# First attention of an audio-tower kernel: Q and K projected in three blocks of 128 rows ahead of all scores, scores of three units at once, and the high and low splits handed to other engines

## The chip, the cores and the metric

The kernel runs on the 8 cores of one Trainium2 chip. Every core computes one of the 8 batch elements and runs the same program; the cores exchange nothing. The metric is the device time of the slowest core in microseconds (us). PE is TensorE, DVE VectorE, ACT ScalarE, POOL GpSimd, SP SyncE.

## The reference, cut to what matters

Three stages follow one another: a windowed attention that shrinks 1024 tokens to 256, a Mamba-like block, and a mixture-of-experts feed-forward block with an attention inside. The change is in the first attention, with a small reordering in the attention of the last block.

```python
# B = 8 (one per core), N = 1024 tokens, C = 192, 12 heads of 16, nw = 4 windows of L = 256 keys
qkv = (x @ qkv_w.T + qkv_b).reshape(B, L, nw, 3, HEADS, HEAD_DIM)
q, k, v = ...                                  # per head and window
q = q.reshape(B, HEADS, nw, 4, L // 4, HEAD_DIM).max(axis=3)      # 64 queries for each window
logits = einsum('bhwqd,bhwkd->bhwqk', q, k) * HEAD_DIM ** -0.5
o = einsum('bhwqk,bhwkd->bhwqd', softmax(logits), v)
h = o @ proj_w.T + proj_b
# then: layer norm, state-space block, router, gated feed-forward with 12-head attention over 256 tokens
```

## The kernel before

All engines are programmed by hand: each has its own list of instructions, written out in order in one file, and waits on semaphores (`pe.wait_ge(k_low, 2)`). There is no scheduler, so an instruction that waits holds back everything behind it on its engine.

**Splits.** A product of two 32-bit arrays is made as several passes of a faster format: each array is split into a high part (a copy rounded to the format, `xah`, `wah`, `xbhl`, `wbh`) and a low part (array minus high part, `xal`, `wal`, `wbl`). A projection of one block of output rows and 512 tokens (`tb` 0 or 1) takes five matmuls: high by high, low by high, high by low and two on the last 64 input channels, where high and low parts are stacked. High parts are made by ACT and POOL, low parts by DVE and, for V's weights, POOL.

**Projections.** Q and K have 192 output rows each. They are made in halves of 96 rows (`HC`), so for both token blocks there are 8 blocks of 5 matmuls. Of these 40 matmuls 30 stand ahead of the scores; the last 10 (Q of token block 1) stand behind the first scores. Behind the projections, K gets its bias and is split (`high_k` on ACT, `low_k` on DVE, into `khl`); Q is pooled over 4 tokens (`pool_q`, DVE), gets bias and scale (`scale_q`, DVE), and is masked and split by even and odd head (`high_q` on ACT, `low_q` on DVE, into `qmhl`).

**Units.** The attention has 12 units, 3 for each of 4 windows; unit n covers two pairs of heads. Each unit passes through: scores (PE, 6 matmuls on 32 rows of the array, into one of four banks), `unit_max` (DVE), `unit_exp` (ACT, two instructions), `turn` (PE, 4 transposes), `unit_copy` (out of PSUM, by DVE for n % 3 == 2, else by ACT), `pv1` (PE, products with V). Units come in pairs (`score_pair`), whose matmuls lie on different rows of the array. V is projected in four pieces between units (`values`, 10 matmuls each). After each window DVE reads the sums (`read_heads`), divides and turns them (`normalise1`), and after the fourth PE multiplies by the output weights (L536).

**Order.** All orders are written out: PE has turn(n), then the next pair of scores when n is odd, then pv1(n - 1); ACT has `unit_exp(n + 2)` and then `unit_copy(n)`.

Of the kernel before, what the change touches and what calls it, by code (L numbers as in the profile page):

```python
# [13 lines left out]
F32 = mybir.dt.float32  # L14
# [35 lines left out]
HEADS = [2 * pair + e for j in range(GP) for pair in (j, j + GP) for e in range(2)]  # L50
# [18 lines left out]
def audio_tower(nc, xa_d, xb_d, wa_d, wb_d, cols_d, rows_d, wo_d, wina_d, winb_d, wout_d, wr_d, w1a_d, w1b_d,  # L69
                w2_d, tri_d, out):  # L70
    with ExitStack() as ctx:
# [14 lines left out]
        SC1, TR1, OB1 = (0, 1, 2, 5), (4, 3), (7, 6)  # L86
        VB = (7, 6, 7, 0)
        K1B, Q1B = (4, 3), (7, 6)
# [9 lines left out]
        WARM_CHOICE, WARM_TURNED = 6, 4  # L98
# [35 lines left out]
        def row(name):  # L134
# [3 lines left out]

        va = sb("va", [128, N // 128, H, 32])
# [41 lines left out]
            ("khl", [HC, 2, 2, N], F32R), ("qp", [HC, 2, 2, L // 2], F32), ("qmhl", [HC, 2, 2, 2, L], F32R),  # L181
# [40 lines left out]
        w_high, w_low, x_high, x_low = sem("w_high"), sem("w_low"), sem("x_high"), sem("x_low")  # L222
        wk_high, wk_low, warm = sem("wk_high"), sem("wk_low"), sem("warm")
        wv_high, wv_low = sem("wv_high"), sem("wv_low")
        bv_done = sem("bv_done")
        k_done, k_high, k_low = sem("k_done"), sem("k_high"), sem("k_low")
        q_done, q_pooled, q_scaled = sem("q_done"), sem("q_pooled"), sem("q_scaled")
# [56 lines left out]
        DIRECT3 = 2  # L284
        Q_PARTS, K_PARTS = (0, 1, 0), (0, 0, 1)
# [4 lines left out]
        def score_bank(n):  # L290

            return SC1[n % 4] if n < U else SC[n % 3]
# [26 lines left out]
        def _(sp):  # L319
# [4 lines left out]
            sp.dma_start(cols[:], cols_d).then_inc(cols_in, 16)  # L324
# [25 lines left out]
            for j in range(GP):  # L350
                stack_q(sp, qst3, q3m, 0, j, qk3_stacked[j])
                stack_q(sp, qst3, q3m, 2, j, qk3_stacked[j])
                if j == 0:
# [12 lines left out]
        QK3_STACKED, QK3_STACKED_P = (16 * 5, 16 * 4, 16 * 4), (16, 16 * 2, 16 * 2)  # L366

        @block.tensor
        def _(pe):


            def qk_by_high(bank, at, tb):

                c, n, o = slice(at, at + HC), slice(tb * 512, (tb + 1) * 512), ps[0:HC, bank, :]
                pe.wait_ge(x_high, 2 * tb + 1)
                nc.tensor.matmul(o, wah[:, c], xah[:, n], start=True, stop=False)  # L376
                nc.tensor.matmul(o, wal[:, c], xah[:, n], start=False, stop=False)

            def qk_by_low(bank, at, tb):
                c, n, o = slice(at, at + HC), slice(tb * 512, (tb + 1) * 512), ps[0:HC, bank, :]  # L380
                pe.wait_ge(x_low, 2 * tb + 1)
                nc.tensor.matmul(o, wah[:, c], xal[:, n], start=False, stop=False)
                pe.wait_ge(x_low, 2 * tb + 2)
                nc.tensor.matmul(o, wbl[:, c], xbhl[:, n], start=False, stop=False)
                return nc.tensor.matmul(o, wbh[:, c], xbhl[:, n], start=False, stop=True)
# [8 lines left out]

            def k_high_passes(bank, tb, half):

                c, n, o = slice(C + half * HC, C + (half + 1) * HC), slice(tb * 512, (tb + 1) * 512), ps[0:HC, bank, :]
                nc.tensor.matmul(o, wah[:, c], xah[:, n], start=True, stop=False)
                nc.tensor.matmul(o, wah[:, c], xal[:, n], start=False, stop=False)
                nc.tensor.matmul(o, wbh[:, c], xbhl[:, n], start=False, stop=False)  # L400

            def k_low_passes(bank, tb, half):
                c, n, o = slice(C + half * HC, C + (half + 1) * HC), slice(tb * 512, (tb + 1) * 512), ps[0:HC, bank, :]
                nc.tensor.matmul(o, wal[:, c], xah[:, n], start=False, stop=False)
                return nc.tensor.matmul(o, wbl[:, c], xbhl[:, n], start=False, stop=True)

            def project_k(bank, tb, half):
                qk_by_high(bank, C + half * HC, tb)
                qk_by_low(bank, C + half * HC, tb).then_inc(k_done, 1)

            def project_q(banks, tb, halves):
                for half in halves:
                    qk_by_high(banks[half], half * HC, tb)
                for half in halves:
                    qk_by_low(banks[half], half * HC, tb).then_inc(q_done, 1)
# [11 lines left out]
            def score_pair(p):  # L427

                units = (2 * p, 2 * p + 1)
                if p >= 2:  # L430
                    pe.wait_ge(exp_done, 2 * p - 2)
                for i in range(2):
                    for q, k in ((0, 0), (1, 0), (0, 1)):
                        for n in units:
                            w, r = divmod(n, GP)
                            at = slice(32 * r, 32 * r + 32)
                            mine = slice(w % 2 * 2 * QW, (w % 2 + 1) * 2 * QW)
                            last = nc.tensor.matmul(ps[:, score_bank(n), i * 256:(i + 1) * 256],  # L438
# [1218 lines left out]
```

## Time and profile before

| | us |
|---|---|
| median of 3 runs (lowest, highest) | 117.95 (117.38, 118.69) |
| the profiled execution, own time | 118.06 |
| its span on the slowest core (core 4) | 116.2 |
| spans of the eight cores | 112.0 to 116.2 |

Busy on core 4, share of the span: PE 89%, PE weight loads 66%, DVE 62%, ACT 53%, POOL 43%. The profile was taken on core 4, the others can be asked as well. The time around the span is 118.06 - 116.2 = 1.86 us. A share of busy time is a mean over stages with different limits, so the stages are read one by one from the timeline.

### The profile page before, as it was taken

The page shows a single profiled execution, that of the slowest core. Times are in us where ns is not written, and L with a number is a line of the kernel's source. Part 1 is how long each engine was busy: PE and PEld are TensorE (multiplying, and loading weights), DVE is VectorE, ACT ScalarE, POOL GpSimd, SP SyncE. Part 2 cuts the span into 40 slices and gives each one's busy share as a digit, 9 for nine tenths or more (in the row PEclk, how much of TensorE's full clock was granted, in tenths as well). Part 3 has the DMA queues.
Part 4 walks back from the last instruction along what each step waited for, and adds up shares of the span by engine and source line. Part 5 has one row for each costly group of instructions (what it writes and reads, how often), then busy time and mean ns, then how long its engine had stood idle before and what let it go on. Part 6 is the DMA issues. An engine that isn't in the chain of part 4 may idle for free.

```text
span 116.2 us, 2481 instructions; the slowest of 8 cores (112.0 to 116.2 us)
## 1 busy us (share of the span) xinstructions
PE 103.5 (89%) x938; PEld 77.1 (66%) x941; DVE 72.6 (62%) x186; ACT 61.1 (53%) x137; POOL 50.1 (43%) x78
## 2 busy tenths in 40 slices
PE   5959939999999888979999999889999998999870
PEld 2326618787787667659966875454589987687460
DVE  0227888668682875876978733667553448597552
ACT  0533084867657871065997230530374299899400
POOL 8303919999994000430722002560588986000000
PEclk9999997699999999996899999999999999999999
DMA  2989999981230000000000000000006981000002
GB/s 92 136 203 298 231 217 233 398 349 60 57 67 3 8 0 0 0 0 6 0 0 3 0 0 6 0 0 0 0 6 133 228 210 41 6 0 0 0 0 68
DMA packets 4489, 8.88 MB, mean 76 GB/s; under 512 B 973, under 2 KB 2509, under 8 KB 4350
## 3 DMA queue, kind: packets, MB, share of 16 engines
q1 hardware_dynamic: 3486, 7.72, 25.5%
q10 hardware_dynamic: 800, 0.56, 2.0%
q0 software_dynamic: 192, 0.46, 1.6%
q8 instruction: 7, 0.11, 0.4%
q14 instruction: 4, 0.03, 0.1%
HBM read 6.42 MB, written 0.20 MB: 57 GB/s over the span
## 4 chain that ended last, share of the span: by engine, by line
PE 63%; DVE 15%; DMA 6%; ACT 6%; issue 3%; POOL 2%; ACTq 1%; DVEq 0%
PE ps L448 10%; DMA wb<-in_wb_dram 6%; PE ps L748 5%; PE ps L438 5%; PE ps L810 4%; PE ps L601 3%; PE ps L468 3%; PE ps L390 3%; PE ps L799 3%; PE ps L673 2%; PE ps L776 2%; PE ps L536 2%; DVE beats L1185 2%; PE ps L647 1%; PE ps L814 1%
## 5 line engine op out<-in xcount | busy, mean ns | idle before, releaser
L1298 ACT ACTIVATE prob<-ps,nmax 128x256 f32<-128x256 f32 x48 | 19.6, 479 | 4.9 <-DVE nmax L924 4.8
L924 DVE TENSOR_REDUCE nmax<-ps 128x2 f32<-128x512 f32 x24 | 15.8, 681 | 8.8 <-PE ps L438 4.2
L390 PE MATMUL ps<-onesb 128*128 128x512 bf16 (+1 forms) x62 | 16.0, 408 | 1.5 <-POOL onesb L1450 1.3
L448 PE MATMUL ps<-tri,prob 128*128 128x128 f32 x96 | 15.7, 288 | 0.5 <-ACT prob L1298 0.5
L448 PEld LDWEIGHTS ps<-tri,prob 128*128 128x128 f32 x96 | 10.8, 144 | 3.3 <-ACT prob L1298 1.7
L390 PEld LDWEIGHTS ps<-onesb 128*128 128x128 bf16 x65 | 6.4, 105 | 8.5 <-issue 2.5
L438 PE MATMUL ps<-khl,qmhl 32*128 32x256 f32 x72 | 5.7, 294 | 2.0 <-DVE khl L884 2.0
L438 PEld LDWEIGHTS ps<-khl,qmhl 32*128 32x128 f32 x72 | 4.6, 184 | 3.1 <-issue 2.9
L1514 POOL TENSOR_TENSOR rs<-vv,mhalf 128x2 f32<-128x2 f32 (+1 forms) x5 | 3.2, 646 | 7.4 <-DVE vv L1011 7.3
L1555 POOL TENSOR_TENSOR w<-w 128x576 f32<-128x576 f32 x3 | 4.2, 1413 | 4.2 <-DVE yhat L1200 4.2
L468 PE MATMUL ps<-probT,va 128*32 128x64 f32 x192 | 5.2, 225 | 0.8 <-DVE probT L933 0.8
L1309 ACT ACTIVATE probT<-ps 128x512 f32<-128x512 f32 x8 | 4.8, 603 | 1.1 <-PE ps L448 1.1
L1072 DVE SCALAR_TENSOR_TENSOR acc<-ps,cols,acc 128x253 f32<-128x253 f32 (+2 forms) x12 | 5.2, 475 | 0.2
L810 PE MATMUL ps<-w 128*128 128x192 f32 x24 | 5.3, 330 | 0.0
L1530 POOL TENSOR_TENSOR a<-a,tri 128x768 f32<-128x768 f32 x2 | 2.9, 1472 | 5.4 <-DVE a L1093 5.4
L468 PEld LDWEIGHTS ps<-probT,va 128*32 128x32 f32 x192 | 3.2, 109 | 2.6 <-DVE probT L933 1.2
L776 PE MATMUL ps<-kst,qst 96*128 96x256 f32 x20 | 4.9, 328 | 0.0
L1538 POOL TENSOR_TENSOR rt<-ms,mhalf 128x2 f32<-128x2 f32 x1 | 0.7, 716 | 8.2 <-DVE ms L1139 8.2
L810 PEld LDWEIGHTS ps<-w 128*128 128x128 f32 x24 | 3.8, 190 | 0.4 <-issue 0.4
L376 PE MATMUL ps<-xah,wah 128*96 128x512 f32 x6 | 2.9, 484 | 1.2 <-ACT xah L1267 1.2
L1279 ACT ACTIVATE qmhl<-qp,cols 96x256 fp32r<-96x256 f32 x4 | 1.8, 501 | 3.9 <-DVE qp L899 3.9
L1437 ACT ACTIVATE w<-ps 128x512 f32<-128x512 f32 x3 | 1.8, 598 | 3.8 <-PE ps L748 3.8
(276 smaller groups left out, 281.0 us busy)
## 6 DMA issues: line engine op xcount, KB each, us to landing
w<-in_w_dram SPq DMA_DIRECT2D x1, 1728.0 KB, 18.1
qst<-q3m SPq DMA_DIRECT2D x7, 128.0 KB, 3.4
w<-in_w1a_dram SPq DMA_DIRECT2D x1, 672.0 KB, 14.6
xa<-in_xa_dram SPq DMA_DIRECT2D x2, 256.0 KB, 5.1
rows<-in_rows_dram SPq DMA_DIRECT2D x1, 486.0 KB, 12.3
wina<-in_wina_dram SPq DMA_DIRECT2D x1, 451.0 KB, 7.6
winb<-in_winb_dram SPq DMA_DIRECT2D x2, 225.5 KB, 9.5
w<-in_w1b_dram SPq DMA_DIRECT2D x1, 341.2 KB
```

Source lines behind the costliest of these rows:

```text
L390: nc.tensor.matmul(ps[:, bank, 0:n], onesb[:, 0:128], onesb[:, 0:n], start=True, stop=True)
L438: last = nc.tensor.matmul(ps[:, score_bank(n), i * 256:(i + 1) * 256], qmhl[at, q, w // 2, i, mine], khl[at, k, i, w * KW:(w + 1) * KW], s ...
L448: last = nc.tensor.transpose(ps[:, turn_bank(n), kc * 256 + i * 128:kc * 256 + (i + 1) * 128], prob[:, n % 3, i * 256 + kc * 128:i * 256 + ...
L468: last = nc.tensor.matmul(ps[32 * j:32 * j + 32, OB1[w % 2], r * QW:(r + 1) * QW], va[:, 2 * w + kc, HEADS[4 * r + j], :], probT[:, n % 3, ...
L748: last = nc.tensor.matmul(o, w[:, at:at + m], y[:], start=(i == 0), stop=(i == len(PARTS1) - 1))
L776: last = nc.tensor.matmul(ps[:, SC[(U + n) % 3], i * 256:(i + 1) * 256], qst3[:, pair, e * L + i * 128:e * L + (i + 1) * 128], kst3[:, pai ...
L810: nc.tensor.matmul(ps[:, FB, t * C:(t + 1) * C], y2T[:, j, t * 128:(t + 1) * 128], w2[:, 0, j, :], start=False, stop=False)
L924: nc.vector.tensor_reduce(nmax[:, n % 4, :], ps[:, score_bank(n), :].rearrange("p (a n) -> p a n", a=2), AX.X, ALU.max, negate=True).then_ ...
L1072: nc.vector.scalar_tensor_tensor(acc[:, c, late:L], ps[:, XB[i], 0:L - late], col("cw", c * TAPS + k), acc[:, c, late:L], ALU.mult, ALU.ad ...
L1298: last = nc.scalar.activation(prob[:, n % 3, i * 256:(i + 1) * 256], ps[:, score_bank(n), i * 256:(i + 1) * 256], ACT.Exp, bias=nmax[:, n ...
L1309: nc.scalar.activation(probT[:, n % 3, :], ps[:, turn_bank(n), :], ACT.Copy).then_inc(pt_a, 1)
L1555: last = nc.gpsimd.tensor_tensor(w2[:, 0, j:j + 3], w2[:, 0, j:j + 3], w2[:, 1, j:j + 3], ALU.add)
```

## The change

Q and K are projected in three blocks of 128 output rows: the first 128 rows of Q (head), the first 128 of K (key), and a tail block with the last 64 rows of K and the last 64 of Q. That is 6 blocks of 5 matmuls for both token blocks, and all six stand ahead of the scores, followed by two matmuls whose result is not used (`WARM_SCORES`). The scores of a window's three units are issued together (`score_triple`, 18 matmuls, with a wait between the first and second half of each unit). The weights are loaded in pieces of 128, 192 and 64 columns, part of them now by SP. ACT makes the high part of K's weights in place of POOL. POOL makes the low parts of the second token block of x in place of DVE. The query's scale moves into the masks (`hms`), the bias is one addition over both parts (`bias_q`), and ACT first builds a table of biases (`qkb`). DVE takes `read_heads1` and `finish_heads1` apart and puts instructions of the next units between them. In the last block `hidden3(2)` stands ahead of `direct_scores3`, and the heads and their stacking come in another order.

```diff
+        HEADB, TAILB, KEYB = (2, 7), (1, 3), (0, 4)
...
+                if tb == 0:
+                    sp.dma_start(wb[:, 128:320], wb_d[:, C:2 * C]).then_inc(wk_in, 16)
+                    sp.dma_start(wb[:, 320:384], wb_d[:, 128:C]).then_inc(wk_in, 16)
+                    sp.dma_start(cols[:], cols_d).then_inc(cols_in, 16)
...
+            def score_triple(w):
+                units = range(3 * w, 3 * w + 3)
+                if w:
+                    pe.wait_ge(exp_done, 3 * w - 1)
                 for i in range(2):
+                    if i:
+                        pe.wait_ge(half_done, w + 1)
...
-            project_q((2, 3), 0, (0, 1))
+            project_first()
             pe.wait_ge(wk_high, 2)
-            k_high_passes(0, 0, 0)
-            k_high_passes(1, 0, 1)
+            high_passes(KEYB[0], 0, KEY_COLS)
+            high_passes(TAILB[0], 0, TAIL_COLS)
             pe.wait_ge(wk_low, 2)
...
+            project(KEYB[1], 1, KEY_COLS)
+            project(TAILB[1], 1, TAIL_COLS)
+            project(HEADB[1], 1, HEAD_COLS)
+            keep_warm(5, WARM_SCORES)
             pe.wait_ge(q_low, 2)
             pe.wait_ge(k_low, 2)
-            score_pair(0)
-            score_pair(1)
-            project_q(Q1B, 1, (0,))
+            score_triple(0)
+            pe.wait_ge(wv_low, 2)
+            values(0, 0)
+            values(0, 1)
...
                 if n < 2:
                     pe.wait_ge(k_low, n + 3)
+                    pe.wait_ge(q_pooled, n + 2)
...
-                if n % 2 and n + 3 < U:
-                    score_pair((n + 3) // 2)
+                if n % 3 == 1 and n + 2 < U:
+                    score_triple(n // 3 + 1)
...
-            hidden3(0)
-            hidden3(1)
+            for k in range(3):
+                hidden3(k)
...
+            for n in range(4, U):
+                if n % 3 == 1:
+                    if n + 3 < U:
+                        unit_max(n + 2)
+                        unit_max(n + 3)
+                    read_heads1(n // 3 - 1)
+                if n % 3 == 2:
+                    unit_copy(n)
+                    if n + 3 < U:
+                        unit_max(n + 3)
+                    finish_heads1(n // 3 - 1)
+            read_heads1(W - 1)
+            finish_heads1(W - 1)
...
+            n = slice(512, 1024)
+            pool.wait_ge(x_high, 3)
+            nc.gpsimd.tensor_tensor(xal[:, n], xa[:, n], xah[:, n].bitcast(F32), ALU.subtract).then_inc(x_low1, 1)
```

**Place 1.** PE, from the last projection ahead of the scores to the second turn. Names are output<-inputs, `khl` and `qmhl` are the split K and Q, L376 to L385 (before) and L394 to L404 (changed) are projections, L390 and L425 (changed) matmuls without use, L448 and L464 turns. Before:

```order
L385 MATMUL ps<-xbhl,wbh 96x512
L438 MATMUL ps<-khl,qmhl 128x256 [waits k_low,q_low]
L438 MATMUL ps<-khl,qmhl 128x256 x23
L376 MATMUL ps<-xah,wah 96x512 [waits x_high]
L377 MATMUL ps<-xah,wal 96x512
L382 MATMUL ps<-xal,wah 96x512 [waits x_low]
L448 MATMUL ps<-tri,prob 128x128 [waits k_low,exp_done,tri_in]
L448 MATMUL ps<-tri,prob 128x128 x3
L421 MATMUL ps<-wah,xah 128x192 [waits q_pooled,wv_low]
```

In the changed kernel:

```order
L404 MATMUL ps<-xbhl,wbl 128x512
L425 MATMUL ps<-onesb 128x512 x2
L453 MATMUL ps<-khl,qmhl 128x256 [waits k_low,q_low]
L453 MATMUL ps<-khl,qmhl 128x256 x8
L453 MATMUL ps<-khl,qmhl 128x256 [waits half_done]
L434 MATMUL ps<-wah,xah 128x192 [waits wv_low]
L435 MATMUL ps<-wal,xah 128x192
L464 MATMUL ps<-tri,prob 128x128 [waits k_low,q_pooled,exp_done,tri_in]
L464 MATMUL ps<-tri,prob 128x128 x3
L464 MATMUL ps<-tri,prob 128x128 [waits q_pooled,k_low,exp_done]
```

The projections that stood around the first turn are gone from there; one piece of V (L434 to L438) stands ahead of the first turn, and the second turn follows the first directly and waits for pooled Q.

**Place 2.** DVE, the end of the first attention; `probT` is the copy of a turned unit, `otA` and `oT` the outputs being read, divided and turned. Before:

```order
L933 COPY probT<-ps 128x512 [waits pv_done,t_done]
L944 STREAM_TRANSPOSE otA<-ps 128x192 [waits pv_done]
L949 RECIPROCAL rsum<-otA 128x6 [waits o_read]
L951 TENSOR_TENSOR otA<-otA,rsum 128x6x16 [waits o_step]
L957 STREAM_TRANSPOSE oT<-otA 128x192 [waits o_step]
L992 TENSOR_TENSOR bo<-rows,ps 128x192 [waits rows_in,bv_done]
```

In the changed kernel:

```order
L946 COPY probT<-ps 128x512 [waits pv_done,t_done]
L962 RECIPROCAL rsum<-otA 128x6 [waits o_read]
L964 TENSOR_TENSOR otA<-otA,rsum 128x6x16 [waits o_step]
L970 STREAM_TRANSPOSE oT<-otA 128x192 [waits o_step]
L957 STREAM_TRANSPOSE otA<-ps 128x192 [waits pv_done]
```

Between the last copy and the last read of the outputs there now stand the three instructions that finish the window before.

## Rows read from the trace of the kernel before

**Rows 1.** Spans and mean granted TensorE clock of cores 3 and 4.

```profile
core 3: 112.1 us, clock 1.000
core 4: 116.2 us, clock 0.971
```

**Rows 2.** Timeline of core 4, start: start us, us, instruction, idle before it.

```profile
9.73 0.34 POOL L1459 CAST wah<-wa 128x192 fp32r<-128x192 f32 x1 [5.67 <-DMA wb<-in_wb_dram]
...
10.20 0.63 ACT L1267 ACTIVATE xah<-xa 128x512 fp32r<-128x512 f32 x1 [1.79 <-DMA xb<-in_xb_dram]
...
11.21 0.56 POOL L1464 CAST wah<-wa 128x192 fp32r<-128x192 f32 x1 [0.84 <-DMA wb<-in_wb_dram]
...
11.59 0.72 DVE L877 TENSOR_TENSOR xbhl<-xb,xbhl 64x512 fp32r<-64x512 f32 x1
...
17.40 1.79 PE L438 MATMUL ps<-khl,qmhl 32*128 32x256 f32 x24 [1.97 <-DVE khl L884]
```

**Rows 3.** Chain that ended last, core 4: start us, us, what; one matmul, groups.

```profile
22.60 0.23 PE ps L377
...
25.06 0.91 PE ps L438 x12
...
26.25 0.12 PE ps L422
...
27.27 0.36 PE ps L468 x16
27.63 0.59 PE ps L448 x4
...
45.10 2.22 PE ps L536 x12
...
89.18 1.62 PE ps L787 x12
...
94.67 0.33 PE ps L810 x2
```

**Rows 4.** Groups by form, POOL, core 4: subtractions; count, then busy us, mean ns.

```profile
L1485 POOL TENSOR_TENSOR winal<-wina,winah 128x448 fp32r<-128x448 f32 x2 | 2.3, 1142 | 0.2
...
L1467 POOL TENSOR_TENSOR wal<-wa,wah 128x192 fp32r<-128x192 f32 x1 | 0.6, 592 | 0.1
```

**Rows 5.** Core 4, window 17.4 to 24 us: busy by engine, PEclk, DMA share, GB/s.

```profile
17.40:24.00 6.60, 6.60 (x44) 5.24 (x45) 4.86 (x8) 4.20 (x10) 6.09 (x8) 0.74 1.05 332
```

**Rows 6.** Timeline of core 3, first scores and what follows them.

```profile
15.56 1.66 PE L438 MATMUL ps<-khl,qmhl 32*128 32x256 f32 x24 [1.11 <-DVE khl L884]
...
17.29 0.84 ACT L1298 ACTIVATE prob<-ps,nmax 128x256 f32<-128x256 f32 x2 [2.17 <-DVE nmax L924]
18.02 0.68 ACT L1273 ACTIVATE khl<-ps,cols 96x512 fp32r<-96x512 f32 x1
...
18.73 0.75 DVE L884 SCALAR_TENSOR_TENSOR khl<-ps,cols,khl 96x512 fp32r<-96x512 f32 x1 [0.28 <-ACT khl L1273]
19.40 0.68 DVE L892 TENSOR_REDUCE qp<-ps 96x128 f32<-96x512 f32 x1
```

**Rows 7.** Timeline of core 3, end of the first attention.

```profile
39.27 0.69 DVE L933 COPY probT<-ps 128x512 f32<-128x512 f32 x1
40.51 0.38 DVE L944 STREAM_TRANSPOSE otA<-ps 128x192 f32<-128x192 f32 x1 [0.55 <-PE ps L468]
40.93 0.19 DVE L949 RECIPROCAL rsum<-otA 128x6 f32<-128x6 f32 x1
...
42.02 0.59 PE L536 MATMUL ps<-wo,oT 128*128 128x192 f32 x2 [0.19 <-DVE oT L957]
```

**Rows 8.** Timeline of core 4, third attention, ahead of its first turn.

```profile
94.14 2.30 ACT L1298 ACTIVATE prob<-ps,nmax 128x256 f32<-128x256 f32 x6
...
95.03 0.66 PE L448 MATMUL ps<-tri,prob 128*128 128x128 f32 x4
```

**Rows 9.** Waits on core 4 up to 46 us: us in total, times, longest.

```profile
POOL aneg L1510 <- ACT small L1338: 5.9, 1, 5.9
```

More of the change, by code:

```diff
@@ L49 @@
 SCALE = float(D) ** -0.5
-HEADS = [2 * pair + e for j in range(GP) for pair in (j, j + GP) for e in range(2)]
+HEADS = [2 * pair + e for pair in (0, 4, 1, 5, 2, 3) for e in range(2)]
 EPS5, EPS6 = 1e-5, 1e-6
@@ L288, in by_vector, with scores_of @@
             return n % 3 == 2 if n < U else n % 3 == 0
-        def score_bank(n):
-            return SC1[n % 4] if n < U else SC[n % 3]
+        HEAD_AT, TAIL_AT, KEY_AT = (1, 6), (3, 5), (2, 4)
+        PAIR_AT = [divmod(32 * p, 128) for p in range(PAIRS)]
+        ROWS_OF = (slice(0, 128), slice(0, 64))
+        UNIT_PAIRS = ((0, 4), (1, 5), (2, 3))
+        def scores_of(n):
+            bank = SC1[n % 4] if n < U else SC[n % 3]
+            return ps[:, bank, :].rearrange("p (a n) -> p a n", a=2)
         def turn_bank(n):
@@ L349, in _ @@
             sp.wait_ge(q3_high, 4)
-            for j in range(GP):
+            for j in STACK_ORDER:
                 stack_q(sp, qst3, q3m, 0, j, qk3_stacked[j])
                 stack_q(sp, qst3, q3m, 2, j, qk3_stacked[j])
-                if j == 0:
+                if j == STACK_ORDER[0]:
                     sp.wait_ge(q3_low, 4)
@@ L375, in qk_by_high @@
                 pe.wait_ge(x_high, 2 * tb + 1)
[L376 to L385, printed above, removed]
+                nc.tensor.matmul(o, wh, xah[:, n], start=True, stop=False)
@@ new lines, in high_passes, with low_passes @@
+                pe.wait_ge(x_low1 if tb else x_low, 1)
+                nc.tensor.matmul(o, wh, xal[:, n], start=False, stop=False)
+                pe.wait_ge(x_low1 if tb else x_low, 2)
+                nc.tensor.matmul(o, wb_, xbhl[:, n], start=False, stop=False)
+            def low_passes(bank, tb, c):
+                n, o = slice(tb * 512, (tb + 1) * 512), ps[:, bank, :]
+                wl, wb_ = wal[:, c], wbl[:, c]
+                nc.tensor.matmul(o, wl, xah[:, n], start=False, stop=False)
+                nc.tensor.matmul(o, wb_, xbhl[:, n], start=False, stop=True).then_inc(proj_done, 1)
@@ new lines, in project_first @@
+            def project_first():
+                o, c = ps[:, HEADB[0], :], HEAD_COLS
+                pe.wait_ge(x_high, 1)
+                nc.tensor.matmul(o, wah[:, c], xah[:, 0:512], start=True, stop=False)
+                nc.tensor.matmul(o, wal[:, c], xah[:, 0:512], start=False, stop=False)
+                pe.wait_ge(x_low, 1)
+                nc.tensor.matmul(o, wah[:, c], xal[:, 0:512], start=False, stop=False)
+                pe.wait_ge(x_low, 2)
+                nc.tensor.matmul(o, wbl[:, c], xbhl[:, 0:512], start=False, stop=False)
+                nc.tensor.matmul(o, wbh[:, c], xbhl[:, 0:512], start=False, stop=True).then_inc(proj_done, 1)
@@ L387, in keep_warm, with project @@
+            def project(bank, tb, c):
+                high_passes(bank, tb, c)
+                low_passes(bank, tb, c)
             def keep_warm(bank, count, n=512):
@@ L393, in _ @@
             keep_warm(7, WARM_START)
[L395 to L415, printed above, removed]
             def values(k, i):
@@ L820, in _ @@
             direct_scores3(1)
-            hidden3(2)
             for t in range(T2):
@@ L972, in _ @@
             unit_max(1)
+            low_k(1, 1)
+            pool_q(1, 1)
             unit_max(2)
-            low_k(1, 1)
             pool_q(1, 0)
             unit_max(3)
-            pool_q(1, 1)
-            scale_q(1, 0)
-            scale_q(1, 1)
+            bias_q(1)
+            unit_max(4)
+            unit_copy(2)
             low_q(1, 0)
             low_q(1, 1)
-            for n in range(U):
-                unit_copy(n)
-                if n % 2 and n + 3 < U:
-                    unit_max(n + 3)
-                    unit_max(n + 4)
-                if n in (4, 7, 10):
-                    normalise1((n - 4) // 3)
-            normalise1(W - 1)
+            unit_max(5)
+            for n in range(4, U):
[11 more added lines that the diff above has]
+            finish_heads1(W - 1)
             dve.wait_ge(bv_done, 1)
@@ L1328, in _ @@
             unit_copy(1)
+            unit_exp(3)
+            high_q(1)
             unit_exp(4)
@@ L1558, in _ @@
             pool.wait_ge(k3_high, 2)
-            for j in range(GP):
+            for j in STACK_ORDER:
                 stack_k(pool, kst3, k3m, 1, j, qk3_stacked_p[j])
-                if j:
+                if j != STACK_ORDER[0]:
                     pool.wait_ge(q3_low, 4)
```

208 lines of the change are left out of this document (111 added, 97 removed).

## The prediction

> **What bounds the kernel now.** I read the spans of the cores first. The slowest, core 4, is 4.1 us behind core 3 [rows 1], so a part of the time is what single cores suffer. Two causes show: the landing of the inputs, and the clock. In the window from 17.4 to 24 us PE was granted 0.74 of full speed on core 4 [rows 5], while core 3 had all of it in its whole span [rows 1]; the mean 0.74 is a mixture of the full level, 2.4 GHz, and of half of it, 1.2 GHz. PE had stood idle for 1.97 us ahead of its scores on core 4 and 1.11 us on core 3 [rows 2, 6].
>
> Next the start, in the timeline of core 4. The second half of x is there at 10.20 (ACT begins its high part), K's weights at 9.73. From then on DVE has one split after the other to make, and PE begins the scores at 17.40 after waiting 1.97 us for the last of them, K's low parts (L884) [rows 2]. So ahead of the scores DVE sets the pace.
>
> Last the units. On core 3, with the full clock, the stretch from the first score to the first output product lasts 42.02 - 15.56 = 26.46 us [rows 6, 7], and PE is nearly always busy in it: 10 projections of 0.23 (2.3), 6 pairs of scores of 0.91 (5.5), 40 matmuls of V at 0.11 to 0.12 (4.5), 12 turns of 0.59 (7.1) and, up to the last turn, 10 products of 0.36 (3.6) [rows 3]. That is 23.0 of the 39.27 - 15.56 = 23.7 us to DVE's last copy [rows 6, 7], so PE stands still for about 0.7 us there. After the copy come 2.75 us to L536.
>
> **The change part by part.** *Projections.* 8 blocks of 5 become 6 of 5, ten matmuls fewer, 2.3 us of PE. I cost a matmul at 0.23 though it has 128 stationary columns and not 96: V's matmuls have 128 and follow one another at 0.12 [rows 3], so the load fits under 0.23. The ten that go are those behind the first scores: the 30 ahead stay 30.
>
> *Start of the scores.* DVE is relieved of the second block's low parts (0.72 for one, two of them [rows 2]), and of a part of pooling and scaling, and is no longer last. POOL now makes those low parts. It takes 1.14 us for 448 columns and 0.59 for 192 [rows 4]; by the straight line through both, 512 columns take 1.28. From ACT's start at 10.20: high part 0.63, two subtractions of 1.28 with small gaps, to 13.5. Only then can PE make the third of the key block's five passes: 3 x 0.23, then tail and head, 10 x 0.23, then two unused matmuls, 0.46, which makes 17.0. The other road to the scores (PE's tail block at 12.2, bias table on ACT, pooled Q, four low parts on DVE at 0.4 to 0.7 each) ends at about 15.8 by the same way of counting and is hidden. So the scores can start 0.4 earlier than at 17.40. Against that x's second half has to wait for more: SP sends parts of K's weights and the columns ahead of it. The bytes ahead of it on both queues hardly grow (20 KB), but 384 short rows are new. If they cost nothing, the half lands as now. At the other end they cost as much as rows of V's weights: 256 of those arrived between 10.20 and 11.21 [rows 2], so 384 could cost 1.5 us. Most of the bytes only change place, so I take 0.3. Start of the scores: 0.1 earlier, between 0.4 earlier and 1.1 later.
>
> Here a page bears on it: the Trainium skill, "DMA: Bandwidth & Descriptors", section Specifications, gives 512 bytes as the least size at which a transfer reaches line rate. The tail's rows have 256 bytes, the columns 164. No row here separates that cost; by the page the upper end would be the likelier one, and the scores would start later than now.
>
> *Triples.* A pair, 12 matmuls on two row groups, takes 0.91; 12 matmuls on one row group take 1.62 (L787) [rows 3]. So two groups run beside each other. If a third one adds its own issue time, 18 matmuls take 1.35; if it runs wholly beside the others, about 1.0; the added wait between the halves costs part of that. I take 1.35, between 1.0 and 1.6. Four of them, 5.4, replace six pairs, 5.5: nothing gained in PE's own time. The Trainium skill, "TensorEngine Tiling (Array Packing)", Key Properties, says that different tiles can load and multiply in parallel; by that the 1.0 would be right, and the four triples would save 1.4 us.
>
> *What fills PE while softmax runs.* I follow the waits of the changed order from the first score (time 0) with durations of [rows 3, 6, 7]. Scores end at 1.35, V's first piece at 2.47. DVE's maximum starts at 1.45 and takes 0.69, exp 0.84, so the first turn starts at 3.07: PE idle 0.6. The second turn needs pooled Q out of its bank, and this sits behind other work: ACT makes the tail's high part only after the first exp (2.91 to 3.6), then DVE the low part (0.7) and the pooling (0.68), to 5.0. PE idle 1.4. Before, the ten projections filled just these gaps; what they cost in PE time they gave back as cover. On ACT, `unit_exp(n + 2)` stands ahead of `unit_copy(n)`. With triples, exps 5 and 9 hang on late maxima (5 behind Q's low parts, 9 on the triple that PE issues only after turn 7), and copies 3 and 7, long ready, stand behind them: PE idle 0.5 to 0.75 ahead of the product of unit 3, 0.1 at unit 7, 0.4 at unit 9, and 0.1 to 0.3 at the triple 2 and at V's third piece. Sum of new idle time: 3.1 to 3.6. PE's work to the last copy is 20.7. The last copy therefore starts at 23.8 to 24.25, where it was at 23.7: later by 0.1 to 0.5.
>
> *The tail.* From the copy to L536 were 2.75 us. Now finish of window 2 stands between copy and last read on DVE: 0.6 until DVE is free, 1.1 for the three instructions (40.93 to 42.0 for the same ones), then read and finish, 1.5 [rows 7]: 3.2. That is 0.45 more. Stage: 0.5 to 1.0 longer, I take 0.75.
>
> *Last block.* `hidden3(2)` ahead brings ACT's exps (94.14 [rows 8]) forward by about 1.6, the time of the matmuls that now stand behind it [rows 3]. But PE's own queue ahead of the first turn (95.03 [rows 8]) lasts until 94.67 + 0.33 = 95.0 [rows 3], so at most 0.1 is gained. The stacks arrive in time now and are asked for later: nothing. POOL's queue behind its new work, the splits of later weights, comes 2 x 1.28 later, less what its two casts for K took; at its end POOL had waited 5.9 us for ACT (L1510) [rows 9], which covers it. Without that cover up to 2 us would be late.
>
> Sum on the profiled execution: 118.06 - 0.1 + 0.75 - 0.1 = 118.6. It stands 0.1 above the median, so I forecast 118.5 against 117.95, 0.5% slower.
>
> **The rivals.** *Faster.* The triples run at 1.0 (four times 0.35, 1.4 us) and the slowest core loses its low clock. On core 4 the stretch of the units took 45.10 - 17.40 = 27.70 [rows 2, 3], on core 3 26.46; the difference of 1.2 is the low clock [rows 5]. For it: PE now works up to the scores without the 1.97 us pause. Against it: two pauses, 0.6 and 1.4, follow within 2.5 us. With one of both the time is 117.1 to 117.3, with both 115.9. It decides when the idle time behind the first scores is under about 1 us. Chance of more than 1% faster: 0.25.
>
> *Slower.* The second half of x lands 1.5 us late through the short rows, and PE, in order, stands with everything behind it on POOL's low parts. Then scores start 1.1 us later and the time is 118.06 + 1.1 + 0.75 - 0.1 = 119.8. It decides from a landing 1 us later. For it: K's low parts no longer set the start, so each delay of x goes straight into the scores. Chance: 0.28.
>
> *The change does not do what it says,* in that scores do not start earlier and ten matmuls fewer save nothing; that is my forecast's own ground, with 118.5.
>
> **How the numbers follow.** Within 1% (1.2 us, about what a measurement of this kernel can tell from no change): 0.47. The range takes triples at 1.0 and the start at its best, 118.5 - 1.4 - 0.3 with part of the clock, 116.2; and the late landing, 119.9. More than 1.9 us of gain needs both parts of the first rival.
>
> **What would show it.** Right: projections end 0.5 us or less ahead of the first scores; POOL's two subtractions of 1.3 us stand in front of PE's third key pass; PE idle 0.6 and 1.4 around the first turn; ACT's copy 7 right behind exp 9 though its turn was done; last copy to L536 3.2 us. Wrong: a triple near 1.0, no pause ahead of the second turn, or the full clock on all cores between 17 and 24 us.

## The result, and the profile after

The changed kernel takes 120.68 us (median of 21 runs, 118.62 to 122.19) against 118.53 us for the kernel before, run beside it (21 runs, 116.79 to 119.95). The ratio is 1.0171, with a 95% interval from 1.0134 to 1.0207: slower by 1.3 to 2.1%, where I had said 0.5% and a range up to 119.9. Medians here are of all runs and ratios of the fast ones alone (in slow ones cores lag at a lower clock); the profiled executions of the changed kernel, `tail_early_warm`, `hidden_ahead`, `head_behind` and `before_ahead` were slow ones, so I read all traces core by core.

The first view is the spans of all cores, of the changed kernel (span in us, mean granted clock).

```profile
core 0: 115.1 us, clock 0.985
core 1: 116.9 us, clock 0.971
core 2: 119.3 us, clock 0.943
core 3: 115.6 us, clock 0.966
core 4: 116.4 us, clock 0.971
core 5: 116.3 us, clock 0.964
core 6: 117.3 us, clock 0.956
core 7: 116.5 us, clock 0.969
```

Before, core 3 had needed 112.1 us with all of its clock, and core 4 116.2 [rows 1]. Now no core has all of it, and the quickest, core 0, is 3.0 us behind the old core 3. A single line of the page, the granted clock in 40 slices of the span of core 2, says where:

```profile
PEclk9999999999755559999999999999999999999999
```

The fives lie between 30 and 45 us, in the first attention. The stretch from the first score (L453) to the first output product (L549) is the stage that the change rewrites. The windows of exactly that stretch on cores 0 and 2 (start and end; length; busy us and instructions of PE, PEld, DVE, ACT, POOL; granted clock; DMA share; GB/s), then parts of it on core 2:

```profile
16.12:45.30 29.18, 24.53 (x360) 18.72 (x359) 19.74 (x39) 18.15 (x46) 17.97 (x22) 0.94 0.40 124
```

```profile
16.66:49.55 32.89, 28.48 (x360) 21.97 (x360) 20.18 (x39) 18.60 (x46) 17.63 (x22) 0.79 0.32 101
```

```profile
19.00:24.00 5.00, 3.04 (x32) 2.18 (x31) 3.32 (x6) 3.46 (x10) 4.70 (x5) 1.00 1.05 370
...
28.00:31.00 3.00, 1.93 (x37) 1.42 (x38) 2.19 (x5) 1.88 (x5) 2.73 (x5) 1.00 0.22 48
31.00:38.00 7.00, 6.98 (x63) 5.29 (x60) 3.15 (x7) 3.31 (x8) 4.17 (x5) 0.52 0.15 32
38.00:45.00 7.00, 6.93 (x79) 5.69 (x76) 3.75 (x8) 3.80 (x9) 0.00 (x0) 0.51 0.00 0
```

The other six cores need 29.4 to 30.1 us. Before, it was 26.46 on core 3 and 27.70 on core 4 [rows 2, 3, 7]: five cores had 26.5 and three, with a low clock, 27.7 to 28.0. The mean over the cores went from 27.0 to 30.2, the mean first score from 16.47 to 16.52, and from L549 to the end it is 69.7 to 69.8 on the quickest cores instead of 70.1. So the time came from this one stretch. Nor is it an accident of the one execution profiled: in none of the 21 runs of the changed kernel has any core a mean granted clock above 0.985. Read the four windows of core 2 in order. TensorE is at its full level of 2.4 GHz while it is idle two fifths of the time (3.04 of 5.00), and a third of it again ahead of 31; then it is granted half, 1.2 GHz, while it has no gap left. On core 0 the same happens at 23 us, after this (timeline of core 0: start, length, instruction, idle before it and what ended it):

```profile
12.51 0.50 PE L398 MATMUL ps<-xbhl,wbh 128*128 128x512 f32 x1 [0.58 <-POOL xbhl L1506]
...
16.12 1.32 PE L453 MATMUL ps<-khl,qmhl 32*128 32x256 f32 x18
17.37 0.36 PE L434 MATMUL ps<-wah,xah 128*128 128x192 f32 x1
```

```profile
19.15 0.63 PE L464 MATMUL ps<-tri,prob 128*128 128x128 f32 x4 [0.41 <-issue]
21.26 0.63 PE L464 MATMUL ps<-tri,prob 128*128 128x128 f32 x4 [1.49 <-DVE qp L902]
```

```profile
23.00:27.00 4.00, 4.00 (x48) 3.43 (x46) 1.76 (x4) 3.69 (x10) 3.65 (x6) 0.57 0.64 237
```

The pauses are close to those of the forecast: 0.6 (0.41 of it is named here) and 1.5, for 0.6 and 1.4. What follows them, half clock from 23.2 to 26.6 on core 0, is not in its sum.

### The profile page after: what moved, and what is told of

Same layout as the page of the kernel before. It is cut to its first block, busy times and chain, and to the rows that moved or that the text cites. A ratio compares the mean times of both kernels' runs of the same rounds, so it can differ in the third digit from the quotient of the medians.

```text
span 119.3 us, 2477 instructions; the slowest of 8 cores (115.1 to 119.3 us)
## 1 busy us (share of the span) xinstructions
PE 105.1 (88%) x930; PEld 77.6 (65%) x933; DVE 71.6 (60%) x182; ACT 62.6 (52%) x144; POOL 52.0 (44%) x80
## 4 chain that ended last, share of the span: by engine, by line
PE 61%; DVE 13%; ACT 9%; DMA 5%; POOL 4%; issue 3%; SPq 2%; DVEq 0%; POOLq 0%; ACTq 0%
PE ps L464 11%; DMA xb<-in_xb_dram 5%; PE ps L761 5%; PE ps L453 4%; PE ps L823 3%; PE ps L484 3%; PE ps L614 3%; PE ps L425 3%; PE ps L812 3%; PE ps L686 2%; PE ps L789 2%; PE ps L549 2%; DVE beats L1209 2%; ACT prob L1338 2%; ACT acc L1409 2%
## 5 line engine op out<-in xcount | busy, mean ns | idle before, releaser
L464 PE MATMUL ps<-tri,prob 128*128 128x128 f32 x96 | 17.2, 307 | 2.4 <-DVE qp L902 1.5
L425 PE MATMUL ps<-onesb 128*128 128x512 bf16 (+1 forms) x64 | 17.7, 429 | 1.5 <-POOL onesb L1489 1.3
L464 PEld LDWEIGHTS ps<-tri,prob 128*128 128x128 f32 x96 | 11.7, 153 | 5.2 <-ACT prob L1338 3.1
L425 PEld LDWEIGHTS ps<-onesb 128*128 128x128 bf16 x67 | 6.8, 109 | 9.5 <-issue 4.1
L484 PE MATMUL ps<-probT,va 128*32 128x64 f32 x192 | 6.3, 262 | 1.1 <-ACT probT L1348 0.6
L453 PE MATMUL ps<-khl,qmhl 32*128 32x256 f32 x72 | 5.8, 350 | 0.8 <-DVE qmhl L914 0.6
L484 PEld LDWEIGHTS ps<-probT,va 128*32 128x32 f32 x192 | 4.0, 130 | 3.4 <-issue 1.7
L453 PEld LDWEIGHTS ps<-khl,qmhl 32*128 32x128 f32 x72 | 3.9, 216 | 2.9 <-PE ps L453 1.2
L1391 ACT ACTIVATE xnah<-ps,cols 128x256 fp32r<-128x256 f32 x1 | 0.6, 563 | 6.3 <-PE ps L563 6.3
```

Source lines behind the costliest of these rows:

```text
L425: nc.tensor.matmul(ps[:, bank, 0:n], onesb[:, 0:128], onesb[:, 0:n], start=True, stop=True)
L453: last = nc.tensor.matmul(scores_of(n)[:, i, :], qmhl[at:at + 32, q, w // 2, j, mine], khl[at:at + 32, k, j, w * KW:(w + 1) * KW], start=( ...
L464: last = nc.tensor.transpose(ps[:, turn_bank(n), kc * 256 + i * 128:kc * 256 + (i + 1) * 128], prob[:, n % 3, i * 256 + kc * 128:i * 256 + ...
L484: last = nc.tensor.matmul(ps[32 * j:32 * j + 32, OB1[w % 2], r * QW:(r + 1) * QW], va[:, 2 * w + kc, HEADS[4 * r + j], :], probT[:, n % 3, ...
```

## Experiments

Theory: the idle time behind the first scores costs twice, once as waits, and again because TensorE is put at half clock soon after it on every core. Rivals: the clock is a bystander of the chain of waits; the splits given to GpSimd are the cost; another projection order is harmless and something else in the triples is slow. The table has all twelve; the stage is first score to first output product, by core. They were run in three rounds, each beside the kernel before (medians 118.61, 119.02 and 118.70), so compare ratios across rounds and not medians; intervals are 0.7 to 2.2% wide.

| kernel | runs | median us | ratio to before, 95% | stage, us |
|---|---|---|---|---|
| changed | 21 | 120.68 | 1.0171 (1.0134 to 1.0207) | 29.2 to 32.9 |
| warm_gaps | 12 | 118.92 | 0.9961 (0.9885 to 1.0036) | 27.6 to 28.3 |
| tail_early | 12 | 118.61 | 0.9998 (0.9934 to 1.0062) | 25.9, 26.4; six 27.6 to 28.9 |
| before_warm | 12 | 116.90 | 0.9920 (0.9858 to 0.9982) | 26.5 to 26.6 |
| x_low_vector | 12 | 119.68 | 1.0122 (1.0061 to 1.0183) | 29.7 to 30.7 |
| splits_later | 4 | 120.82 | 1.0123 (1.0053 to 1.0193) | 28.6 to 31.2 |
| tail_early_warm | 6 | 116.48 | 0.9744 (0.9668 to 0.9820) | seven 26.3 to 26.5, one 30.7 |
| all_early | 7 | 115.54 | 0.9692 (0.9646 to 0.9737) | 26.4 |
| hidden_ahead | 10 | 119.27 | 0.9988 (0.9880 to 1.0095) | 26.5 to 29.4 |
| warm_gaps_splits | 4 | 117.57 | none; before 118.70 | 27.5 |
| head_behind | 10 | 119.97 | 1.0093 (1.0034 to 1.0151) | 27.1 to 33.8 |
| before_ahead | 4 | 123.51 | 1.0404 (1.0313 to 1.0496) | 29.6 to 35.5 |
| all_early2 | 6 | 114.94 | 0.9715 (0.9646 to 0.9784) | six 25.8 to 25.9, 27.0, 27.8 |

**The gaps filled with unused work.** `warm_gaps` adds ten matmuls of ones to the changed kernel and touches no other engine.

```
             values(0, 1)
+            keep_warm(5, 2)
...
                 turn(n)
+                if n == 0:
+                    keep_warm(5, 6)
                 if n == 4:
+                    keep_warm(2, 2)
```

> The changed kernel with ten matmuls of ones added in the first attention, whose results nobody reads: two ahead of the first turn, six between the first and the second turn, two ahead of the third triple of scores. No operand, wait or order of another engine changes. Theory (the idle of TensorE around the first two turns is what puts every core at half clock for 3.4 us and more, and this costs more than the waits themselves): the granted clock stays near 1.0 in the stage on most cores, the stretch from the first score to the first output projection goes from 29.2 to 32.9 down to 27.9 to 28.7, and the time from 120.7 to about 119.2. Rival (the waits in the chain are the whole loss, the clock is a bystander): nothing of the chain moves, the stretch stays near 30 and the time within 0.4 of 120.7.

Timeline of core 0, the first two turns, and the window of its stage:

```profile
19.16 0.63 PE L464 MATMUL ps<-tri,prob 128*128 128x128 f32 x4
21.27 0.63 PE L464 MATMUL ps<-tri,prob 128*128 128x128 f32 x4 [0.19 <-DVE qp L906]
```

```profile
16.14:43.79 27.65, 24.80 (x367) 18.18 (x370) 20.00 (x39) 18.18 (x46) 17.64 (x22) 1.00 0.40 126
```

The turns start where they did (3.02 and 5.13 after the first score, as against 3.03 and 5.14), so no wait was shortened; the clock is 1.00 and the stage 1.5 us shorter than on core 0 of the changed kernel, 5.2 shorter than on its core 2. The ratio falls from 1.0171 to 0.9961. The rival that the clock is a bystander falls; some 2% of the time was clock.

**The converse, in the kernel before.** `before_ahead` moves the two projections of Q's second half ahead of the first scores, and nothing else: one part of the change alone, without triples, blocks of 128 or new splits.

```
+            project_q(Q1B, 1, (0,))
+            project_q(Q1B, 1, (1,))
             pe.wait_ge(q_low, 2)
             pe.wait_ge(k_low, 2)
             score_pair(0)
             score_pair(1)
-            project_q(Q1B, 1, (0,))
...
-                    project_q(Q1B, 1, (1,))
```

> The converse, in the kernel before: both projections of the second half's Q (2.3 us) moved ahead of the first scores, nothing else; pairs, blocks of 96 rows and the other engines' orders stay. Theory (the cover is what kept the clock and hid the waits): the first score comes 0 to 1.0 later, TensorE then idles 1 us and more around the first two turns, nearly all cores fall to half clock in the stage, and the kernel gets slower than before by 0.5 to 2.0: 119.2 to 120.8. Rival (order of projections does not matter, as VectorE and ScalarE set the pace): 118.0 to 118.8.

Timeline of core 2, and a window of it:

```profile
16.79 1.77 PE L438 MATMUL ps<-khl,qmhl 32*128 32x256 f32 x24
19.47 0.72 PE L448 MATMUL ps<-tri,prob 128*128 128x128 f32 x4 [0.92 <-issue]
21.46 0.36 PE L421 MATMUL ps<-wah,xah 128*128 128x192 f32 x1 [1.27 <-DVE qp L892]
```

```profile
24.00:34.00 10.00, 10.00 (x94) 7.89 (x93) 4.23 (x7) 3.62 (x9) 9.18 (x10) 0.50 0.18 42
```

The sign was as expected, the size beyond it: 1.0404, every core in the stage for 29.6 us or more. The same work in the same pairs, and it is the order that costs 4%. First scores came 1.35 later on the mean of the cores (17.82 for 16.47; 0.37 of it because x landed later), and the stage, though it has lost 2.3 us of projections, grew from 27.0 to 31.0. How much of that is waits and how much clock this run does not separate. Half clock lasts from 22.0 to 42.3 us on core 2, and besides it all eight cores had a granted clock of 0.81, neither of the two levels, for 3 to 7 us around the first scores; what brings the 0.81 no run shows.

**And the kernel before without its own low clock.** `before_warm` puts `keep_warm(5, 6)` ahead of `pe.wait_ge(q_low, 2)`, into the pause of [rows 2].

> The kernel before with six matmuls of ones ahead of the first scores, where TensorE idled 1.3 to 2.2 us on the cores that then fell to half clock (three of the eight). Theory: no core falls to half clock in the first attention; the stretch from the first score to the first output projection is 26.5 on all of them instead of 27.7 to 28.0 on three, and the time goes from 118.5 to 117.3 to 117.8. Rival (what the clock costs there is regained in later waits): 118.3 to 118.7.

All eight cores need 26.5 to 26.6 us and the ratio is 0.9920. Even the kernel before had been paying for a gap on its slowest cores. The length of the pause alone does not decide who pays, though: in the trace of before the three cores that fell had idled 1.31, 2.18 and 1.97 us, and two with 1.81 and 1.46 kept the full clock.

**The chain that makes the second gap.** `tail_early` moves the tail key's split.

```
+            high_k(1, 1)
             unit_exp(0)
-            high_k(1, 1)
             unit_exp(1)
...
             low_k(1, 0)
+            low_k(1, 1)
+            pool_q(1, 1)
             unit_max(0)
             unit_max(1)
-            low_k(1, 1)
-            pool_q(1, 1)
```

> The changed kernel with the split of the last block of keys' second half ahead: on ScalarE high_k(1, 1) ahead of the first exponentials, on VectorE low_k(1, 1) and pool_q(1, 1) ahead of the first maximum; ScalarE idles 4.0 us and VectorE 1.65 us there on core 2, so it should cost nothing. Theory (the chain first exponentials, high_k, low_k, pool_q holds the second turn 1.4 us and starves TensorE): the second turn comes at 3.9 instead of 5.1 after the first score, the stretch to the first output projection shortens by 1.2 from the chain and by up to 1.7 more on cores that keep the full clock; time 118.0 to 119.3. Rival (the third triple and the copies behind the exponentials set the stretch, so an earlier second turn is lost in a later wait): the stretch shortens by under 0.5, time 120.2 to 120.7.

Cores 5 and 3 (PE in the timeline of 5, then the window of its stage, then a window of core 3 behind its third triple):

```profile
18.34 1.34 PE L464 MATMUL ps<-tri,prob 128*128 128x128 f32 x8 [0.42 <-issue]
19.61 1.31 PE L453 MATMUL ps<-khl,qmhl 32*128 32x256 f32 x18
```

```profile
15.33:41.27 25.94, 23.01 (x360) 17.33 (x360) 18.48 (x39) 17.62 (x45) 17.99 (x22) 1.00 0.46 141
```

```profile
29.00:33.00 4.00, 3.99 (x36) 3.29 (x38) 2.95 (x6) 2.54 (x7) 3.69 (x5) 0.57 0.43 92
```

Both turns now run as one, and the stage at full clock is 25.9 to 26.4: 1.3 to 1.7 less than in `warm_gaps`, so the wait was worth that by itself. But the clock fell on six cores still, now later, at and behind the pauses around the third triple. That is why the kernel is only level with the one before. With unused matmuls in those places too (two ahead of the first turn, three ahead of the third triple), which is `tail_early_warm`:

> The tail key's split ahead as in the run of that edit alone (stretch 25.9 to 26.4 at full clock, 27.6 to 28.9 on the seven or so cores that still fell to half clock after the idle around the third triple), with two matmuls of ones ahead of the first turn and three ahead of the third triple. Theory: no core falls to half clock, the stretch is 26.0 to 26.4 on all, and the time 1.2 to 1.8 under that of the tail's split alone: 116.8 to 117.5. Rival (TensorE still waits 0.65 for the copy behind the triple, and the clock still falls): 118.2 to 118.7.

Seven cores keep the clock, where all were expected to; the eighth, core 3, fell to half clock in spite of the five matmuls and needs 30.67. The median is 116.48 us, the ratio 0.9744, 2.5% under that of the same kernel without them.

**Real work as cover.** `head_behind` moves `project(HEADB[1], 1, HEAD_COLS)` of the changed kernel from ahead of the first scores to behind `turn(0)`.

> The changed kernel with one of its projections, the head block of the second half (five passes, 1.15 us), moved from ahead of the first scores to between the first and the second turn, where TensorE waits 1.4 us. Theory (projecting everything ahead took away the work that covered the waits behind the first scores): the first score comes 0.5 to 0.9 earlier, the stretch keeps at most its 27.7 at full clock, and most cores keep the full clock there; time 118.0 to 119.2. Rival (the gaps around the third triple are enough to bring the half clock, or VectorE sets the first score): 119.8 to 120.5.

Core 5, two stretches of PE's timeline:

```profile
20.47 0.63 PE L464 MATMUL ps<-tri,prob 128*128 128x128 f32 x4 [0.33 <-DVE qp L903]
...
27.89 1.31 PE L453 MATMUL ps<-khl,qmhl 32*128 32x256 f32 x18 [1.42 <-DVE qmhl L915]
```

The rival won on the time, but its gap has another cause than the projection's place. The first score came 1.4 us earlier on the mean of the cores; 0.56 of that is x, whose second half was converted at 8.80 here and at 9.36 in the changed kernel, and the 0.86 left is as expected. The gap at the second turn fell from 1.49 to 0.33. The third triple then waits 1.42 on core 5 for the low parts of Q, the two of L915. VectorE on core 5 and on core 1:

```profile
25.23 2.61 DVE L915 SCALAR_TENSOR_TENSOR qmhl<-qp,cols,qmhl 128x256 fp32r<-128x256 f32 x2
```

```profile
24.83 1.19 DVE L915 SCALAR_TENSOR_TENSOR qmhl<-qp,cols,qmhl 128x256 fp32r<-128x256 f32 x2
```

Both pairs start right behind the copy ahead of them, so the pooled Q was not late. On cores 0, 2, 5 and 6 the pair took 2.61 or 2.62 beside GpSimd's subtractions for w1 (25.15 to 28.83 on core 5). On core 1 these begin only at 26.51, the pair took 1.19, the triple did not wait, and the stage is 27.10 at full clock, less than the 27.65 of `warm_gaps`. Six cores fall to half clock behind the wait; core 0, with the same wait, keeps the full clock and needs 28.54. So the real work did close the second gap, and what spoiled the run was a neighbour that the move had brought VectorE's splits beside. Together with a later start of GpSimd's splits it was not run.

**GpSimd's parts.** `x_low_vector` gives the low parts of x's second half back to VectorE, ahead of `pool_q(0, 0)`.

> The changed kernel with the low parts of x's second half back on VectorE (0.69 us each instead of 1.28 on GpSimd), where VectorE idles 1.7 us. Theory: the third pass of the key block no longer waits, the first score comes 0.4 to 0.7 earlier, and the stretch behind it stays as it is; time 120.0 to 120.4. Rival (GpSimd's part in the splits is the main cause of the slowdown, by the late start and by its later work running beside VectorE's): time under 119.5.

ACT and DVE on core 3, whose second half of x is converted at 8.79 here and at 8.77 in the changed kernel, and its first score:

```profile
8.79 0.63 ACT L1299 ACTIVATE xah<-xa 128x512 fp32r<-128x512 f32 x1 [0.53 <-DMA xb<-in_xb_dram]
```

```profile
9.45 0.69 DVE L926 TENSOR_TENSOR xal<-xa,xah 128x512 fp32r<-128x512 f32 x1 [0.71 <-ACT xah L1299]
10.17 0.71 DVE L928 TENSOR_TENSOR xbhl<-xb,xbhl 64x512 fp32r<-64x512 f32 x1
```

```profile
15.07 1.19 PE L453 MATMUL ps<-khl,qmhl 32*128 32x256 f32 x15 [0.34 <-DVE qmhl L914]
```

First score 15.07 against 15.92. The placement on GpSimd costs 0.85 us of start there; in the mean of the cores the first score is 0.83 earlier, 0.11 of it from an earlier landing. The stage is as long as before the edit (30.2 on the mean), with the granted clock at 0.81 for 3 us and more on six cores besides the half clock. The ratio falls from 1.0171 to 1.0122, 0.6 us, but the intervals overlap. It is a real cost in the trace, but not the main one. More of GpSimd's company shows in `splits_later`, where GpSimd starts the splits of w1 only after `pool.wait_ge(q_low, 4)`:

> The changed kernel with one wait added on GpSimd: its splits of w1, which begin at 23.5 on core 2 and run beside VectorE's low parts of the second half's Q (L914, 0.75 to 0.87 us each there against 0.47 in the first half), start only when those are done; GpSimd idles 11 us later on, so nothing waits for it. Theory (GpSimd running beside VectorE stretches those two instructions and holds the third triple of scores): L914 falls to 0.47 to 0.55 each, the third triple comes 0.5 to 0.7 earlier, and the stretch from the first score to the first output projection, where the clock is as it was, shortens by 0.4 to 0.7; time 120.0 to 120.4. Rival (they are stretched by something else, or the third triple then waits for the exponentials): L914 keeps 0.75, or the stretch keeps its 30.0; time 120.4 to 120.9.

VectorE's groups between 20 and 34 us, of core 2 of the changed kernel and of core 5 here (count, then busy us, mean ns):

```profile
L914 DVE SCALAR_TENSOR_TENSOR qmhl<-qp,cols,qmhl 128x256 fp32r<-128x256 f32 x2 | 1.8, 918 | 0.0
```

```profile
L914 DVE SCALAR_TENSOR_TENSOR qmhl<-qp,cols,qmhl 128x256 fp32r<-128x256 f32 x2 | 0.9, 478 | 0.0
```

The mechanism is as expected, 478 ns instead of 918, and on core 5 the third triple no longer waits for it (0.56 on core 0 of the changed kernel, whose half clock was as short); the time does not move by what can be measured (intervals of 1.0171 and 1.0123 overlap). With the clock held up, in `warm_gaps_splits`, both edits together:

> The ten matmuls of ones of the first run and the later start of GpSimd's splits of w1 together. By the splits alone the low parts of Q fell from 0.75 to 0.48 each and the time did not move, with TensorE at half clock around them. Theory (at full clock the third triple waits for those low parts, and this is why the stretch at full clock was 27.65 and not the 27.25 forecast): the stretch is 27.0 to 27.3, the time 0.4 to 0.6 under that of the warm matmuls alone, 118.3 to 118.6. Rival (the maxima and copies behind the triple set it): the stretch keeps 27.65, the time 118.9.

The stage is 27.46 to 27.49 on every core, where it had been 27.64 to 28.29: 0.2 on most, not 0.4 to 0.6. On core 0 the triple starts 0.2 earlier after the first score and the 0.65 of waiting ahead of unit 3's product is gone, but a pause of 0.70 ahead of the third piece of V has come in its place. The median of its four runs is 1.1 below before, but no interval came of so few, and I leave the time open. A word from the Trainium skill, "GPSIMD Engine Reference", section Key points, is that GpSimd shares its SBUF interfaces with VectorE, with contention where a VectorE instruction has two SBUF inputs. L914 has, and the two rows agree.

**The last block.** `hidden_ahead` is the kernel before with `hidden3(2)` called behind `hidden3(1)`.

> The kernel before with the last third of the second attention's hidden layer ahead of the direct scores, the part of the change that moves an instruction group in the last block, by itself. Expected: worth 0.1 to 0.3 behind the first output projection, 0 on the stretch of the first attention; time 118.3 to 118.5. Rival (the group ahead delays the scores that the last block waits for): up to 119.0.

Its interval (0.9880 to 1.0095) says nothing. In its trace, L536 to the end takes 69.8 on the quickest core, against 70.1 before.

**A version that beats both.** `all_early` puts together what the runs found: the tail key's split ahead, x's low parts on VectorE, GpSimd's low parts for the inner projection (`winal`, `winbl`) behind `pool.wait_ge(q_low, 4)`, and two unused matmuls ahead of the first turn. It takes Q's second split forward too.

```
             pool_q(1, 0)
+            bias_q(1)
             unit_max(3)
-            bias_q(1)
             unit_max(4)
-            unit_copy(2)
             low_q(1, 0)
             low_q(1, 1)
+            unit_copy(2)
```

> A candidate: the changed kernel with the tail key's split ahead, the second half's bias, high and low parts of Q ahead of the fourth maximum and of the copy that stood ahead of them, x's low parts on VectorE, GpSimd's low parts of the inner projection's weights behind the low parts of Q, and two matmuls of ones ahead of the first turn. Theory (each wait found was a real one): the third triple no longer waits for Q, the copy of unit 3 comes 0.5 to 0.9 earlier, the stretch is 25.0 to 25.6 at full clock, the first score 0.4 earlier; time 115.3 to 116.6. Rival (the earlier instructions delay the fourth maximum and the exponentials as much as they gain): stretch 26.0 to 26.4, time 116.8 to 117.5.

Window of the stage on core 2:

```profile
16.18:42.62 26.44, 23.07 (x359) 17.46 (x361) 18.65 (x40) 17.49 (x45) 17.87 (x22) 1.00 0.45 136
```

115.54 us, ratio 0.9692. All cores have the full clock in the stage, and 26.42 to 26.45 us of it. That length is the rival's, 26.4, not 25.0 to 25.6, while the time is within what the theory gave: VectorE now reaches the first maximum 0.7 after the triple has ended, with two splits and a pooling ahead of it. So `all_early2` lets two maxima go ahead of `pool_q(1, 1)` and has one unused matmul less:

> The candidate again, with the pooling of the tail's Q behind the first two maxima instead of ahead of them, and one matmul of ones ahead of the first turn instead of two: in the candidate the first maximum came 0.7 after the triple had ended. Theory: first maximum and first turn 0.5 to 0.7 earlier, stretch 25.8 to 26.1 instead of 26.4; time 114.9 to 115.4. Rival (the second turn waits for the pooling instead, or the clock falls on some cores): 115.5 to 116.5.

Six cores need 25.8 to 25.9, as expected, four of them with a granted clock of 0.81 for the first 3 to 4 us. The other two are longer. Core 6 (27.0) had 0.81 for 15 us and never half clock; core 7 had half clock from 19.4 to 22.7 and 0.81 ahead of it and behind it. A window of core 6, and the stage of core 7:

```profile
17.00:31.00 14.00, 13.09 (x160) 10.30 (x162) 10.17 (x18) 9.64 (x24) 7.45 (x10) 0.81 0.65 221
```

```profile
16.54:44.29 27.75, 25.57 (x361) 19.68 (x361) 19.70 (x40) 17.70 (x45) 17.01 (x21) 0.86 0.37 121
```

114.94 us, ratio 0.9715. It cannot be told from `all_early` by these intervals. Either is about 3% faster than the kernel before, and 4 to 5% faster than the change as it was made.

## Why the prediction was wrong, by its own steps

*Start of the scores.* Right within 0.2. I said 0.1 earlier; the mean over the cores moved by 0.05 later. Its parts hold too: GpSimd's subtractions took 1.26 to 1.30 (1.28 forecast by the straight line), TensorE waits in front of the third pass of the key block, 0.58 on core 0, and the second half of x was converted at 9.36 on the mean, 0.37 after the 8.99 of before (0.3 taken; two executions). The slower rival, a landing 1.5 late, did not happen.

*Triples.* 1.25 from a triple to what follows it (16.12 to 17.37 above), against 1.35 taken. At half clock a triple is 2.09 (core 2). The Trainium skill, "TensorEngine Tiling (Array Packing)", Key Properties, says that different tiles can load and multiply in parallel, from which the prediction had its 1.0; the trace shows them beside each other, but with 1.25.

*The pauses.* Right in place and size at the first two turns (0.6 and 1.5 for 0.6 and 1.4). The copy of unit 3 held its product for 0.65 on core 2 (0.5 to 0.75), copy 7 began at 38.33 behind exp 9 (37.60) on core 0. The third triple waited 0.6, not 0.1 to 0.3, because the low parts of Q took 0.92 each beside GpSimd; in `splits_later`, at 0.48 each, it did not wait on core 5.

*The stage at full clock.* 27.2 was forecast for what took 26.5. No core of the changed kernel ran so; with the gaps filled it is 27.65, and 27.47 with Q's low parts at their own speed. This term was 0.3 to 0.4 short, and it doesn't explain the result.

*The tail.* From last copy (42.36) to L549 (45.30) on core 0: 2.94, against 3.2 forecast and 2.75 before. *Last block.* 0.3 gained on the quickest cores, not 0.1; of the move of `hidden3(2)` alone, one core of `hidden_ahead` shows the same 0.3. Which step I had too small I did not trace: on core 3 the first turn comes 48.65 after the first output product, against 49.00 before, and TensorE's queue runs up to it without a pause in the changed kernel.

*The failed step: the clock.* The sum took core 4, which had paid 1.2 us for a low clock already, left that as it was, and added 0.75 us of waits. The text did say that two pauses would follow within 2.5 us, but used it as an argument against a gain only, never as a cost, and only for the slowest core. The runs show that the pauses took the full clock from all eight cores, where three had lost it: 1.5 us on core 0, 1.75 on core 7, 2.3 to 2.5 on five, 5.2 on core 2, where half clock came for 14 us, all measured against the 27.65 of filled gaps. This is the step that separates the 1.7% from the forecast 0.5%: with the gaps filled the ratio is 0.9961. That the ten projections had served as cover for waits was right; that they had also kept the clock, I gave no price. The upper end of my range, 119.9 or 1.7% above 117.95, had been set for a landing of x 1.5 us late. That the result came out close above it is chance, as that landing did not happen. My test was badly placed as well: I had named the full clock between 17 and 24 us as a sign that I was wrong, and it is what the changed kernel shows for most of it. The clock falls late in that window, at 22 to 24 us on seven cores, and at 31 on core 2. The Trainium skill, "TensorE: Matmul & The Clock Gate", section "A second HAM failure mode: psum-queue depth-cycling", tells of short idles between groups of matmuls that come often enough to bring half clock in between. These traces agree, with pauses of 0.4 to 1.5 us.

Why core 2 lost 14 us and core 0 3.4, with pauses alike, no run separates.

## What to carry to other kernels

Work that fills TensorE's waits has two values: it hides the wait, and it keeps the clock. Before moving it away or saving it, price its loss as both, for all cores, and look where the clock would fall some microseconds behind the gap, not in it. When a gap is found, first ask what chain ends it: here a split of K and the pooling behind it stood behind the first exponentials, with 3.9 us of idle ScalarE ahead of these, and their place was worth 1.3 to 1.7 us at full clock. For what gap remains a few unused matmuls help on most cores. And when a step is moved, look at what it then runs beside: in `head_behind` that made a new gap.

## What the runs showed of the hardware

Ten matmuls of ones, 0.2 us each, took the stage from 29.2 to 32.9 us down to 27.6 to 28.3; five, in a better order, from 27.6 to 28.9 down to 26.3 to 26.5 on the cores where they worked, and on one they did not (30.67). Pauses of TensorE of 0.4 to 1.5 us, several within some microseconds, were all that stood ahead of half clock in the changed kernel, on every core. On core 2 the half clock stayed while TensorE was busy 6.98 of 7.00 us. A granted clock of 0.81, neither level, shows in `all_early2`, `x_low_vector`, `before_warm` and `before_ahead` for 3 us and more. And an instruction of VectorE with two operands in SBUF took 918 ns beside GpSimd's subtractions (1.3 us each on four cores of `head_behind`) and 478 ns without them.
